# A recommender tower in which the weight slabs are repacked from 32 to 31, with a reordered start

## The edit

It has four parts. (1) The terms of the x2 weights are packed into 31 slabs instead of 32. The pair products stand in other columns (15 runs instead of 12), and a part of the sums goes into unused corners of other slabs, by six small ScalarE copies per octet instead of four. (2) TensorE does three of the four chunks of the first pair's first dense layer ahead of tile 2, and the fourth after tile 2's first octet; ScalarE takes the last third of tile 2's block-diagonal operand after the first of these chunks. (3) VectorE scales the last two groups of weight slabs in one instruction each, and clears half of the second block-diagonal buffer; ScalarE clears the other half. (4) Field 9 is looked up with one-hots in tiles 1 and 3 only; its table of 1250 rows joins the tables that are rounded in the set-up, and its gather is left out in those tiles.

```diff
-XH = 3
-SPLIT, SPARE = XYR // 2, 3 * P // 4
-SPARED = X - 2 * XH
+QUAD = 32
+SPLIT = XYR // 2
+SPARE_AT = ((1, X, 0, 3, 3), (2, Y, 1, 3, 3), (3, C, 0, 6, 4), (3, C + 4, 1, 6, 4))
+XYC_AT = ((0, 0, 0, 2), (0, XYR, 2, 1))
...
-S_G = S_XYC + XH
+S_G = S_XYC + 2
...
-LOOKUP, LR = {1: 1000, 5: 1000, 2: 1250, 3: 1250, 4: 1250, 7: 1250}, 125
+LOOKUP, LR = {1: 1000, 5: 1000, 2: 1250, 3: 1250, 4: 1250, 7: 1250, 9: 1250}, 125
+EARLY_ONLY, EARLY = 9, (1, 3)
...
-        V_AHEAD = range(6)
+        V_AHEAD = (0, 1, 4, 5)
...
-                    if s == S_1 + 1:
+                    if s == FIRST_SPARE:
                         for r in range(2):
                             pe.wait_ge(s_e0[r], OCT // 2 * (t + 1) + FREE)
...
-            lookup(1, first=True)
+            lookup(1, first=True, early=True)
...
-            with pe.Fori(1, BLOCKS - 1) as g:
+            top1(0, 2, BOTH, slice(0, BLK), (0,))
+            pe.wait_ge(s_lrow, 2)
+            top1(0, 2, BOTH, slice(0, BLK), (1, 2))
+            even_tile(1, ((3,), ()), early=True)
+            odd_tile(1)
+            with pe.Fori(2, BLOCKS - 1) as g:
...
-            term_runs(act_copy, 0, SP_J, RUNS_XY)
+            term_runs(act_copy, 0, SP_J, RUNS_XY).then_inc(s_runs[0], 1)
+            act.wait_ge(s_runs[0], 1)
             term_xys(act_copy, 0, SP_XYC, SP_J).then_inc(s_terms[0], 1)
...
-                act.activation(To[0:XYR, u, o, S_XY:S_G], sums[:, 0:1 + XH], ACT.Copy)
-                act.activation(To[XYR:P, u, o, S_XYC:S_G], sums[:, 1 + XH:1 + 2 * XH], ACT.Copy)
+                act.activation(To[0:XYR, u, o, S_XY:S_G], sums[:, 0:S_G], ACT.Copy)
+                act.activation(To[XYR:P, u, o, S_XYC:S_XYC + 1], sums[:, S_G:S_G + 1], ACT.Copy)
...
-                for h in range(2):
-                    spared = S_1 + 1 + h * SPARED
-                    ins = act.activation(To[SPARE:P, u, o, spared:spared + SPARED],
-                                         sums[h * SPLIT:(h + 1) * SPLIT, 1 + 2 * XH:N0], ACT.Copy)
+                for q, j, h, c, n in SPARE_AT:
+                    ins = act.activation(To[q * QUAD:(q + 1) * QUAD, u, o, S_1 + 1 + j:S_1 + 1 + j + n],
+                                         sums[h * SPLIT:(h + 1) * SPLIT, 1 + c:1 + c + n], ACT.Copy)
...
             fill_blockdiag(0, 0, first=True)
+            act.wait_ge(s_cast, 6)
+            act.wait_ge(s_rest, 4)
+            act.memzero(BD[1][:, 0:ZERO_B]).then_inc(s_zero, 1)
...
-            fill_blockdiag(1, 0)
+            fill_blockdiag(1, 0, groups=range(2))
             copy_z(1, 1)
-            with act.Fori(1, BLOCKS - 1) as g:
+            copy_h1(0, BOTH, (0,))
+            fill_blockdiag(1, 0, groups=(2,))
+            copy_h1(0, BOTH, (1, 2))
+            even_tile(1, ((3,), ()))
+            odd_tile(1)
+            with act.Fori(2, BLOCKS - 1) as g:
...
-                if i >= 6:
-                    for n, s in enumerate(SLABS[4 * i:4 * i + 4]):
-                        ins = dve.tensor_scalar(V[:, s, :], bank[:, W_BANKS[i], n * H:(n + 1) * H], scale_sb[:, s:s + 1],
-                                                None, ALU.mult)
-                    ins.then_inc(s_v[1], 1)
-                    return
...
-            lookup_columns(0, 1, first=True)
+            lookup_columns(0, 1, first=True, early=True)
             dve.wait_ge(s_cast, 6)
-            dve.memset(BD[1][:], 0.0).then_inc(s_zero, 1)
+            dve.memset(BD[1][:, ZERO_B:K], 0.0).then_inc(s_half, 1)
+            dve.wait_ge(s_half, 1)
             set_ones(1)
```

More of the change, by code:

```diff
@@ L67 @@
 C_ONE = XYR + F
[L70 to L85, removed]
+LO1 = C_ONE
+BLOCK_X, BLOCK_C, HALF = LO1 + 32, LO1 + 96, 16
+RUNS = ((LO1 + 1, X, X, ((2, 3, 8, 8), (3, 1, 1, 1))),
+        (LO1 + 7, X, X + 1, ((2, 1, 8, 8),)),
+        (LO1 + 9, C, C, ((10, 1, 1, 1),)),
+        (LO1 + 19, C, C + 1, ((5, 1, 2, 2),)),
+        (LO1 + 24, C, C + 2, ((2, 2, 4, 4), (2, 1, 1, 0))),
+        (LO1 + 28, C, C + 3, ((2, 2, 4, 4), (2, 1, 1, 0))),
+        (BLOCK_X, X, X + 2, ((4, HALF, 4, 4), (2, 1, 1, 0))),
+        (BLOCK_X + 2, X, X + 3, ((4, HALF, 4, 4), (2, 1, 1, 0))),
+        (BLOCK_X + 4, X, X + 4, ((4, 8, 1, 0), (4, 1, 0, 1))),
+        (BLOCK_X + 36, Y, Y + 4, ((4, 8, 1, 0), (4, 1, 0, 1))),
+        (BLOCK_X + 8, X + 4, X + 4, ((2, 32, 8, 8), (4, 1, 1, 1))),
+        (BLOCK_X + 24, X + 3, X + 3, ((2, 32, 8, 8),)),
+        (BLOCK_X + 25, X + 2, X + 3, ((2, 32, 8, 8), (3, 1, 2, 2))),
+        (BLOCK_C, C, C + 4, ((4, 4, 1, 0), (4, 1, 0, 1))),
+        (BLOCK_C + 16, C, C + 8, ((8, 2, 1, 0), (2, 1, 0, 1))))
+NQ = LO1 + 128
 assert (C, X, Y, F) == (0, 10, 18, 26)
-RUNS, NQ = pair_runs(C_ONE + 1, (SQUARES, NEIGHBOURS, THIRDS, FOURTHS, OCTS, LAST2))
 def run_pairs(c, l, m, dims):
[L91 to L96, removed]
+    for i in itertools.product(*(range(d[0]) for d in dims)):
+        yield tuple(at + sum(a * d[k] for a, d in zip(i, dims)) for k, at in ((1, c), (2, l), (3, m)))
+assert sorted(c for run in RUNS for c, _, _ in run_pairs(*run)) == list(range(LO1 + 1, NQ))
+HI1 = NQ
 R0, R1 = XYR + NF, HI1 - LO1
@@ L122 @@
 assert 2 * XYR == P and (X - NG) * NF <= P
+QUADS_OF = [list(range(S_1 + 1 + j, S_1 + 5 + j)) for j in (X + 4, Y + 4, X, Y, C, C + 4)]
+QUADS_OF += [[S_1 + 9, S_1 + 10, S_XYC, S_XYC + 1], [S_1, S_XY, S_G]]
+V_ORDER = sum(QUADS_OF, [])
+V_AT = {s: i for i, s in enumerate(V_ORDER)}
 OWN_XY, REST_XY = (Y - X) * F, (F - Y) * X
@@ L172, in chunks_of, with fields_of, same_size @@
     return range(CHUNK0[f], CHUNK0[f] + LOOKUP[f] // LR)
-def same_size(rows):
-    return [f for f in LOOKUP if LOOKUP[f] == rows]
+def fields_of(early):
+    return [f for f in LOOKUP if early or f != EARLY_ONLY]
+def same_size(rows, early):
+    return [f for f in fields_of(early) if LOOKUP[f] == rows]
 def row_numbers(np):
@@ L189, in weight_scale @@
     w[0, S_1 + 1:S_1 + N1] = 1.0
+    spares = {(q, j) for q, j0, _, _, n in SPARE_AT for j in range(j0, j0 + n)}
     row = {(l, m): c - LO1 for run in RUNS for c, l, m in run_pairs(*run)}
@@ L193, in weight_scale @@
         for j in range(F):
-            others = {tuple(sorted((l, j))), tuple(sorted((m, j)))} - {(l, m)}
-            if all(row.get(p, P) > r for p in others):
+            taken = lambda p, k: ((row[p] // QUAD, k) in spares, row[p])
+            others = [(p, k) for p, k in ((tuple(sorted((l, j))), m), (tuple(sorted((m, j))), l))
+                      if p in row and p != (l, m)]
+            if all(taken(p, k) > taken((l, m), j) for p, k in others):
                 w[r, S_1 + 1 + j] = 1.0 / {1: 6, 2: 2, 3: 1}[len({l, m, j})]
[L197 to L200, removed]
+    for q, j in spares:
+        spare = w[q * QUAD:(q + 1) * QUAD, S_1 + 1 + j]
+        assert not spare.any()
+        spare[:] = 1.0
+    w[XYR:P, S_XYC + 1] = 0.0
+    return w[:, V_ORDER]
 def dlrm_program(nc, ids, ids_lookup, rows, tables, dense_t, w1, w2t, b1, b2, wt1, bt1, wt2, bt2, wt3, scale, ident,
@@ L343, in dlrm_program @@
         FREE = 1
+        ZERO_B = K // 2
         GRAM_MOVES = NG + X - 2 * NG
         HALVES = 2 * OCT
-        SLABS = [*range(S_1 + 1 + X, NS), *range(S_1 + 1, S_1 + 1 + X), *range(S_XYC, S_G), S_1, S_XY, S_G]
+        SLABS = [S_1 + 1 + j for lo, hi in ((X + 3, Y), (Y + 3, F), (X, X + 3), (Y, Y + 3), (C, X)) for j in range(lo, hi)]
+        FIRST_SPARE = S_1 + 1 + X
+        SLABS += [*range(S_XYC, S_G), S_1, S_XY, S_G]
+        assert sorted(V_ORDER) == sorted(SLABS) == list(range(NS))
         Z2_SLABS = NS - 3
-        QUADS = -(-NS // 4)
+        QUADS = len(QUADS_OF)
         W_BANKS = (2, 3, 4, 5, 0, 1, 4, 5)
-        V_AHEAD = range(6)
+        V_AHEAD = (0, 1, 4, 5)
         V_DVE = (4, 5, 6, 7)
@@ L362, in pair_columns @@
         def pair_columns(slab, at, dims):
-            ks = tuple(d[0] for d in dims)
-            return strided(slab, at, [[math.prod(ks[i + 1:]), k] for i, k in enumerate(ks)])
+            return strided(slab, at, [[cs, n] for n, cs, _, _ in dims])
         def term_runs(copy, role, slabs, runs):
             for c, l, m, dims in runs:
-                a, r, steps = ((l, m, [(n, sl, sm) for n, sl, sm in dims]), (m, l, [(n, sm, sl) for n, sl, sm in dims]))[role]
-                j0 = 2 * SPARED if c - LO1 >= SPARE else 0
-                ks = tuple(d[0] for d in dims)
+                a, r, steps = ((l, m, [(n, sl, sm) for n, _, sl, sm in dims]),
+                               (m, l, [(n, sm, sl) for n, _, sl, sm in dims]))[role]
+                j0 = C_SPARE if c >= BLOCK_C else 0
                 to = strided(slabs, j0 * slabs.ap[1][0] + c - LO1,
-                             [*([math.prod(ks[i + 1:]), k] for i, k in enumerate(ks)), [slabs.ap[1][0], F - j0]])
+                             [*([cs, n] for n, cs, _, _ in dims), [slabs.ap[1][0], F - j0]])
                 term = strided(V1, v1_row(a, r) + j0,
@@ L379, in term_runs, with term_xy @@
             return ins
-        def term_xy(copy, role, slabs, j0, j1, x0, x1, at):
```

(100 more changed lines are left out.)

72 lines of the change are left out of this document (36 added, 36 removed).

## The program it belongs to

```python
e = jnp.stack([tbl_0[ids[:, 0]], ..., tbl_25[ids[:, 25]]], axis=1)      # [2048, 26, 32]
x1 = einsum('bik,bjk,hij->bhk', e, e, W1) + b1[None, :, None]           # 128 maps
x2 = einsum('bik,bjk,hij->bhk', x1, e, W2) + b2[None, :, None]          # 128 maps
z = concatenate([x1, x2], axis=1).sum(-1)                               # [2048, 256]
h = maximum(concatenate([z, dense_ctx], 1) @ W_top1 + b_top1, 0)        # 512
h = maximum(h @ W_top2 + b_top2, 0)                                     # 256
y = h @ W_top3                                                          # [2048, 1]
```

## Baseline

| | before |
|---|---|
| time, median of 3 runs (lowest to highest) | 468.0 us (465.63 to 470.57) |
| time of the profiled execution, and its span | 465.46 us, 463.7 us |
| TensorE busy (share of the span) | 449.3 us (97%) |
| VectorE, ScalarE, GpSimd busy | 324.1 us, 304.9 us, 314.3 us |
| TensorE in 60 to 70 us and 70 to 80 us | busy 7.59 and 7.78 us, granted clock 1.00 and 0.66 |
| one look-up of six fields on TensorE (L624) | 56 products in 2.38 us |
| four chunks of the first dense layer, tile 2 | 99.77 to 101.74 us and 104.69 to 106.67 us |
| ScalarE, one copy of L847 (32x128), of L842 (64x96) | 265 ns, 242 ns |
| ScalarE, one rounding of the tables (L794) | 1684 ns, three of them |
| GpSimd, from one gather to the next | 1.25 us |
| VectorE, transpose of tile 2's second group (L1031) | at 85.33 us, after 4.39 us idle behind a gather |

### One profiled run, no edit

One profiled execution on the slowest core, in us unless ns is written; L12 is line 12 of the kernel. 1 busy time (PEld: TensorE's weight loads), 2 busy tenths in 40 slices (PEclk: granted clock), 3 DMA queues, 4 the chain that ended last, 5 costly groups with the idle time before them and its releaser, 6 DMA issues.

```text
span 463.7 us, 11533 instructions
## 1 busy us (share of the span) xinstructions
PE 449.3 (97%) x4512; PEld 430.4 (93%) x4512; DVE 324.1 (70%) x449; ACT 304.9 (66%) x789; POOL 314.3 (68%) x328
## 2 busy tenths in 40 slices
PE   5999987999999999999999999999999999999997
PEld 4879987999999999999999999999999999999996
DVE  4579999694959495967879495949697695955000
ACT  4578745857666775858576666768585756676552
POOL 5787777777777777777777777777777777770000
PEclk9999997999999999999999999999999999999999
DMA  9662121211212120212112021202021121010000
GB/s 209 149 155 41 16 55 13 42 28 22 49 17 53 13 55 13 54 13 43 25 20 47 15 52 13 55 13 54 13 54 13 21 47 17 16 15 9 1 9 0
DMA packets 27303, 17.95 MB, mean 39 GB/s; under 512 B 11481, under 2 KB 24976, under 8 KB 27280
## 3 DMA queue, kind: packets, MB, share of 16 engines
q1 hardware_dynamic: 14688, 12.10, 10.0%
q0 software_dynamic: 10368, 5.33, 8.7%
q10 hardware_dynamic: 2224, 0.21, 0.4%
HBM read 15.81 MB, written 0.01 MB: 34 GB/s over the span
## 4 chain that ended last, share of the span: by engine, by line
PE 87%; DVE 8%; ACT 3%; DMA 1%; issue 1%; DVEq 0%; ACTq 0%
PE bank L610 24%; PE bank L652 23%; PE bank L596 15%; PE bank L624 7%; PE bank L680 6%; PE bank L670 3%; PE bank L671 3%; PE bank L552 2%; DVE one_hot_sb L991 2%; ACT sums_sb L805 1%; DVE products_sb L1049 1%; PE bank L549 1%; DVE blockdiag_sb L985 1%; PE bank L688 1%; PE bank L672 1%; PE bank L553 1%
## 5 line engine op out<-in xcount | busy, mean ns | idle before, releaser
L524 POOL DMA_INDIRECT embedding_sb<-tbl,idx_all_sb x324 | 314.1, 969 | 102.0 <-issue 98.4
L652 PE MATMUL bank<-sums_sb,shared_sb 128*128 128x128 f32 x1024 | 118.2, 276 | 0.0
L652 PEld LDWEIGHTS bank<-sums_sb,shared_sb 128*128 128x128 f32 x1024 | 115.6, 192 | 2.6 <-issue 2.6
L991 DVE TENSOR_TENSOR one_hot_sb<-lookup_ids_sb,bank 125x2048 bf16<-125x2048 int32 (+1 forms) x30 | 115.1, 3878 | 0.0
L855 ACT ACTIVATE sums_sb<-bank 128x432 f32<-128x432 f32 x128 | 67.9, 530 | 50.7 <-PE bank L610 48.6
L610 PE MATMUL bank<-blockdiag_sb,shared_sb 128*128 128x108 f32 x512 | 66.2, 284 | 0.0
L610 PE MATMUL bank<-blockdiag_sb,products_sb 128*128 128x108 f32 x512 | 64.5, 279 | 0.0
L610 PEld LDWEIGHTS bank<-blockdiag_sb,shared_sb 128*128 128x128 f32 x512 | 61.4, 196 | 0.0
L610 PEld LDWEIGHTS bank<-blockdiag_sb,products_sb 128*128 128x128 f32 x512 | 59.7, 192 | 0.0
L869 ACT ACTIVATE blockdiag_sb<-shared_sb 32x256 f32<-32x256 f32 (+1 forms) x96 | 43.6, 454 | 8.2 <-DVE shared_sb L1031 7.0
L596 PEld LDWEIGHTS bank<-blockdiag_sb,shared_sb 128*80 128x80 f32 x512 | 42.3, 157 | 6.4 <-issue 5.2
(11 more groups left out here) (97 smaller groups left out, 492.3 us busy)
## 6 DMA issues: line engine op xcount, KB each, us to landing
lookup_ids_sb<-ids_lookup SPq DMA_DIRECT2D x15, 384.0 KB, 3.6
embedding_sb<-tbl,idx_all_sb POOLq DMA_INDIRECT x324, 2.4
w_top_sb<-w_top_in SPq DMA_DIRECT2D x2, 512.0 KB
sums_sb<-gram_sb SPq DMA_DIRECT2D x64, 16.0 KB
sums_sb<-w2t SPq DMA_DIRECT2D x1, 640.0 KB, 9.7
blockdiag_sb<-tbl SPq DMA_DIRECT2D x4, 156.2 KB
sums_sb<-w2t SPq DMA_DIRECT2D x1, 512.0 KB, 8.2
sums_sb<-gram_sb SPq DMA_DIRECT2D x32, 8.0 KB
```

Source lines behind the costliest of these rows:

```text
L524: pool.indirect_dma_start(out=E[u][:, f * K:(f + 1) * K], out_offset=None, in_=tables[f], in_offset=bass.IndirectOffsetOnAxis(ap=idx_all[: ...
L652: mm = pe.matmul(z, V[rows, s, :], T[rows, s, COLS[u]], start=n in (0, Z2_SLABS), stop=n in (Z2_SLABS - 1, NS - 1))
L991: dve.tensor_tensor(one_hot[:, c:c + m * n, :].rearrange("p (f c) b -> p f c b", f=m), ids_sb[u][0:LR, i:i + m, :].unsqueeze(2).broadcast_ ...
```

## Expected

TensorE was taken to bound the kernel from tile 1 on, the chain through ScalarE and VectorE before it. Slab -3.4, start +2.1, tile 2 +1.6, look-up +0.4 gave +0.7 us: 468.5 us, range 464.0 to 471.0.

## Timing with the edit

| | before | after |
|---|---|---|
| median (lowest to highest), 7 runs each | 467.79 us (465.63 to 470.57) | 464.6 us (462.82 to 465.19) |
| profiled execution, time and span | 465.46 us, 463.7 us | 464.71 us, 462.9 us |
| TensorE busy | 449.3 us | 447.1 us |
| VectorE, ScalarE busy | 324.1 us, 304.9 us | 331.7 us, 332.0 us |

The account below looks back on a forecast made before the run.

Parts of the forecast that it names:

- the case named for the faster side: Before tile 1: the shorter idle time leaves TensorE at the full clock, giving 465 us.
- The slab: In TensorE's slab sum: one slab fewer gives 0.225 us a tile, 3.4 us over the 15 tiles behind tile 0.
- Tile 1 later by 2.1 us: At the start, through ScalarE and VectorE: added set-up work outweighs savings, so tile 1 starts some 2.1 us later.
- Five more weight copies: On ScalarE before tile 1: they cost about 1.1 us on top of 4.87 us.
- the clearing: At the start: half of the clearing saves 1.5 of 2.94 us.
- the scaling: At the start: scaling with fewer instructions saves about 0.9 of 2.07 us.
- the one-hots: At the start: ten more one-hot chunks on 56 cost 1.4 us of 7.69 us.
- the roundings and subtractions: At the start: larger tables cost some 0.3 us in each of two roundings, 0.35 in each of two subtractions, 1.3 together.
- Two waits before tile 2, 1.6 us: Around tile 2: the copy of z costs about 0.9 us, the operand's last third about 0.7 us.
- Field 9: Gathers were ready before tile 2, so leaving it out gains nothing; its look-up in tile 3 costs 0.4 us.
- the slower rival: Two further ScalarE copies make TensorE wait in two octets per tile: 13 us, 481 us; slower by over 1%, chance 0.07.

Follow-up runs that it names:

- the first comparison: The changed kernel with all four parts, timed against the kernel before, 7 runs each: 464.6 against 467.79 us, ratio 0.9921.

## Afterwards

### Why the prediction was wrong

The prediction said 468.5 us, that is 0.5 us slower (its own sum of +0.7 on 468.0 gives 468.7); the kernel became faster, 464.6 against 467.79 us. The main cause is one product of 128 columns less per tile in the matrix engine's sum over slabs. In the traces the steady tile takes 25.45 us with 32 products, in the old kernel and in the changed one with the product put back, and 25.23 us with 31, in the changed kernel and in the old one with a product left out: 0.22 us a tile, 3.4 us in 15 tiles. Left out of the old kernel alone it took 3.55 us off at equal granted clock (465.35 to 461.80 us), and put back into the changed kernel alone it brought 467.02 us beside 465.65 of the old one (ratio 1.0014, 0.9986 to 1.0041). With the repacking as the only part of the change the ratio was 0.9919, like that of all four parts, though only 2.1 us of it were left at equal clock.

That product was in the sum. What made the forecast miss is what was set against it. Forecast was +0.7 us and measured -3.2, 3.9 us apart: 1.2 are the start of tile 1, 0.5 the octets of tile 1, of which fewer ran at the lower clock, and 2.4 the difference between the traces, which lie 0.8 us apart, and the medians; against them stand 0.2 by which the slab gave less and the waits cost more. The measured 464.6 us lie inside the range of 464.0 to 471.0, but by luck: the case named for the faster side, a tile 1 wholly at the full clock, is not what the trace shows, where its first octet ran at half speed.

- **The slab, -3.4 us: right.** The slab sum of a tile went from 7.21 to 7.00 us, and TensorE is busy throughout from tile 3 to the last tile, so every tile gives it back. Put back or left out at equal clock, the product made 3.1 and 3.55 us, the 3.1 across two comparisons.
- **Tile 1 later by 2.1 us: too large, 0.91 measured.** This term failed. Five more weight copies were put at 1.1 us on top of 4.87 and cost 0.45: the mean copy became shorter, 0.35 instead of 0.49 us, and the price of 0.2 us for each further one was too high. VectorE also stood idle 0.31 instead of 0.67 us before the clearing, which was not foreseen. The terms for the scaling (about 1.0 saved), the clearing (1.44 saved), the one-hots (1.33 added), and the roundings and subtractions (0.27 and 0.33 each, two of both) held.
- **Two waits before tile 2, 1.6 us: right.** They were 0.81 us for the copy of z and 0.48 us for the last third of the operand, about 1.7 us with their latencies. With only the dense chunks put back, the span was 460.7 us instead of 462.9, and 1.7 of these 2.2 us arose around tile 2. The moved chunks fill no idle time, as was said.
- **Field 9: right that it gives nothing at this pace, incomplete behind it.** Its look-up in tile 3 cost 0.43 us as priced. Without it tile 1 started 1.8 us sooner and the lower clock was absent, but of 4.5 us won by the end of tile 1's octets only 2.0 were left at the end: tile 3 then waited 1.32 us for its operands, and tiles took 25.33 us instead of 25.23 behind the gathers. The prediction called the gathers ready and did not price how little slack 20 gathers of 1.25 us, 25.0 us, leave under a tile of 25.2. Not every execution runs into it: with the dense chunks put back as well, the tiles took 25.23 us with the same 20 gathers.
- **The clock, left out of the sum: this is the second step that failed, and the larger one.** The prediction named the lower clock behind the idle time before tile 1, but only as a case in which it would be there or not. In fact its length varies from run to run of one kernel: runs of the old kernel stood at mean granted clocks of 0.993, 0.989, 0.985 and 0.981, at 465.35, 467.62, 469.76 and 470.83 us, and its 35 runs with a known clock never passed 0.993. The traced one is at 0.993 and 465.46 us, a quick execution, and the prediction added a sum that describes it to a median of 468.0. The Trainium skill, "TensorE: Matmul & The Clock Gate", section "What's actually happening", states that the number of products that run slow varies between runs of one kernel; the traces agree: octets of tile 1 at half speed until about 79 us in the old kernel's execution and 83 us in that of the old kernel with one product left out, whose start differs by that product only.
- **What the clock gave back.** At equal clock the parts of the change other than the product cost 2.5 us (467.88 against 465.35 us). Their mix of clocks returned 1.9 us of it: six of twelve runs at 0.996. In the one of these that left a trace, the clock fell in tile 0, whose delay the idle time before tile 1 took up (1.67 us of it were left, instead of 3.50), and tile 1 ran at full clock. The Trainium skill, "TensorE: Matmul & The Clock Gate", section "What's actually happening", puts the penalty of the slow stretch at under 1% of a typical kernel's span and advises against fitting to a certain number of slow products; here a step of 2.3 us is 0.5%, small indeed, and yet most of the size of the whole effect.
- **ScalarE, the slower rival: refuted.** This was the case in which two more small copies per octet hold TensorE up, 481 us. The small copies of an octet went from 1.04 to 1.46 us, and in some octets took up ScalarE's gap of 0.36 us, but TensorE showed no wait for them; by the code their bank is written again only by the octet after the next.

Two things stay open. That the shorter idle time before tile 1 causes the better mix of clocks is supported, not isolated: the three kernels whose traces show 4.64, 4.85 and 5.18 us of idle time had none of 48 runs above 0.993, the five with 3.50 us or less had 19 of 44 at 0.996 or more (but also seven below 0.992). One of these five idle times, 1.67 us, is itself short because the clock had fallen in tile 0, and every kernel with runs above 0.993 also has the short set-up, which changes more than this idle time. And the parts add up to about 2.5 us less (3.1 less for the product, 0.6 more for the rest with its clocks), where the first comparison gave 3.7 by its ratio (2.4 to 5.0); the clocks of the old kernel's runs in that comparison are not known but for the traced one, and the old kernel at 0.993 took 465.77 us on one chip and 465.35 us on another.

### What to carry to other kernels

When one engine is busy from end to end, price its removed work from the row of its steady tile and multiply; that term held within 0.3 us. Add a sum read from a trace to the time of that traced execution, not to the median, and look at the granted clock of every run before explaining a difference below one per cent. Before pricing an earlier start, compare the period of the feeder (here 20 gathers, 25.0 to 25.4 us) with the period of the tile: where they are that close, time won at the start can be taken back within a few tiles.

### What was not expected of the hardware

- Runs of the old kernel fall into groups by their mean granted clock: on one chip 11 runs at 0.993 took 464.48 to 465.84 us, four at 0.989 or 0.988 took 467.37 to 467.89 us, and one each at 0.985 and 0.981 took 469.76 and 470.83 us.
- What the lower clock costs depends on where it falls. With the product put back, one execution had it (0.50) in tile 0, behind a wait of 1.74 us, and still began tile 1's `z_sums` 2.05 us sooner than the changed kernel's, whose clock fell in tile 1.
- With its idle time before tile 1 cut to 2.55 us, one execution kept the full clock there and lost it behind a wait of 2.97 us one tile later; another kept it throughout, with waits of 2.50 and 1.32 us.
- The pace of the gathers is not the same in every execution: with 20 gathers per tile, VectorE's waits for their second group follow each other every 25.2 us in the old kernel's trace (110.38 to 412.96 us, twelve tiles) and every 25.4 us in the trace of the repacking alone (111.58 to 416.02 us).
